# Two-layer graph attention on eight cores: a buffer of its own for the adjacency rows, two weight splits and the output bias ahead of the first norm, eight swapped tiles in every group

## The chip, the cores and the metric

The kernel runs on the eight cores of one Trainium2 chip. Each core computes two of the sixteen graphs and holds all the weights; the cores exchange nothing. The metric is the device time in microseconds of the slowest core. A core has TensorE (PE; its weight loads are listed as PEld), VectorE (DVE), ScalarE (ACT), GpSimd (POOL) and SyncE (SP), which here issues nearly all DMA transfers.

## The reference

Per graph, x is 512 nodes by 384 features and adj is 512 by 512. Two layers follow each other, each with 12 heads of 32 features, a residual and a layer norm (without scale and shift):

```python
# layer 0 (bias of the scores = adj + adj)
q = x @ Wq.T; k = x @ Wk.T; v = x @ Wv.T + bv                     # 12 heads of 32
scores = einsum('bqhd,bkhd->bhqk', q, k) * 384 ** -0.5 + (adj + adj)
p = softmax(where(row has a nonzero score, scores, -inf)); nan -> 0
x = layernorm(x + einsum('bhqk,bkhd->bqhd', p, v) @ Wo.T + bo)
# layer 1 (mask)
q = x @ Wq + bq; k = x @ Wk + bk; v = x @ Wv + bv
scores = einsum(q, k) / sqrt(32) + beta * adj;  scores = where(adj > 0, scores, -9e15)
x = layernorm(x + einsum(softmax(scores), v))
```

## The kernel before

**Units, groups, waves, slots.** A unit is one layer of one graph, written (layer, graph); a core runs (0, 0), (0, 1), (1, 0), (1, 1). A unit has three groups of four heads, a group has four waves (one for each chunk of 128 query rows), a wave has four slots, so a unit has 48 slots of one 128x512 tile of scores each. `place` says which chunk and head a slot holds. Every engine runs its own program in order, written out slot by slot; semaphores are the only ties. Side jobs (projections q, k, v; the output projection w; transposes x, r, n) hang on slots by the table SCHEDULES.

**A tile's way.** TensorE computes the scores (L944) four slots ahead into one of five PSUM banks. VectorE subtracts them from the bias and takes the row maximum (L1201), which frees the bank. ScalarE takes the exponential and the row sum (L1100). Then the probabilities have to be turned, with the keys on the partitions, in one of two ways. Either TensorE turns the tile (L953, four transposes into a work seat of PSUM, of which there are three) and ScalarE copies it to its home (L1107); or VectorE swaps it in 32x32 blocks (L1221, "swapped") and sixteen DMA transfers per group, `move_group` (L576), carry the blocks to `moved_probs`. At the slots of `weigh_slots` after a group, `weigh_turned` (L981) and `weigh_moved` (L994) multiply by the values, and ScalarE copies the sum out (L1119). In an ordinary group the first two tiles of each wave are swapped, eight in all. Group 1 of unit (0, 0) is "wide" (WIDE, L102): twelve of its sixteen tiles are swapped, each of its turned tiles goes to the one home per head in `turned_probs` (L208), its weighings have other slots, and the group before it is weighed two slots earlier (EARLY_SLOT). `turned_probs` is free again once the group before is weighed (L505 to L510).

**Weights.** Each weight is split into a high and a low part. Pieces 6, 7 and 8 are the v, q and k weights of layer 1 (L382), and land one after the other in the one buffer `raw`. `split_weight` (L635) is GpSimd's: it waits for the landing and for the last job that reads the old weight, writes the high part (L643) and the low part (L645). `load_raw_weight` (L530) is SP's: piece 7 waits until piece 6 is split, piece 8 until piece 7 is. The adjacency rows, two chunks of 128 at a time, land in `adj_raw`, which is a view of the same `raw` (L261); `make_bias` (L665) makes the score bias of them, for layer 1 a mask that `finish_bias` (L1183) completes on VectorE.

**The orders around the change.** In unit (0, 1), the last of layer 0, SP issues piece 6, the moves of group 0, pieces 7 and 8, the moves of group 1, the adjacency rows of the next unit, the moves of group 2 (L580 to L611). GpSimd (L743) places values, finds live rows, spreads the inverse sums, splits piece 6, makes the low part of the attention output (L684, three parts, each after ScalarE's high part), splits piece 7, inverts the deviations of the norm of unit (0, 0) for its four chunks (L704, L707), waits for that norm, splits piece 8, adds the output bias to the rows of graph 1 (L691), then makes the biases of the next unit. VectorE takes mean and variance (L1283) in slots 24, 25, 28, 28 and normalizes (L1288) in slots 26, 27, 29, 30; TensorE transposes the normalized rows (L860) in jobs x at slots 27, 28, 31, 33.

These are the lines that tie SP and GpSimd:

```python
if i > SECOND_PIECES:
    sp.wait_ge(w_pool_out.sem, i - FIRST_PIECES + 1)
load_weight(i)
```

Of the kernel before, what the change touches and what calls it, by code (L numbers as in the profile page):

```python
# [13 lines left out]
N, D, H = 512, 384, 12  # L14
# [14 lines left out]
DMA = 16  # L29
# [56 lines left out]
WIDE_WEIGH_AT = (6, 12, 14)  # L86

EARLY_SLOT = 4

# [12 lines left out]
WIDE = (1,)  # L102
# [41 lines left out]
def is_wide(unit, g):  # L144

    return nth_group(unit, g) in WIDE


# [25 lines left out]
def swap_slot(t):  # L174

    return t if t % GH in (0, 2) else t - 1


def swapped_chunks(unit, g, h):

    if is_wide(unit, g):
        return slice(1, C) if h < 2 else slice(0, C - 1)
    return slice(0, 2) if h < 2 else slice(2, C)


def turned_chunks(unit, g, h):

    if is_wide(unit, g):
        return slice(0, 1) if h < 2 else slice(C - 1, C)
    return slice(2, C) if h < 2 else slice(0, 2)  # L190


def run_of_swapped(unit, t):

    g, chunk, h = place(unit, t)
    chunks = swapped_chunks(unit, g, h)
# [3 lines left out]
def home_of_turned(unit, t):  # L200
# [6 lines left out]
    if is_wide(unit, g):  # L207
        return None, h  # L208
# [40 lines left out]
def two_layer_graph_attention(nc, x, x_turned, adj, wq0, wk0, wv0, bv0, wo0, bo0,  # L249
                              wq1, bq1, wk1, bk1, wv1, bv1, beta, out):  # L250
    with ExitStack() as ctx:
# [9 lines left out]
        adj_raw = raw[:, 0:2 * N].rearrange("p (c n) -> p c n", c=2)  # L261
# [27 lines left out]
        moved_probs = sb("moved_probs", [C, 3 * GH, C, HD])  # L289
# [132 lines left out]
        def weigh_slots(unit, g):  # L422
# [3 lines left out]
            its_slots = WIDE_WEIGH_AT if is_wide(unit, g) else WEIGH_AT  # L426
            return (EARLY_SLOT, *its_slots[1:]) if nth_group(unit, g) + 1 in WIDE else its_slots
# [97 lines left out]
        def _(sp):  # L525
# [10 lines left out]
            def load_adj(unit, half):  # L536
                if bias_out.begun(unit, 2 * half):
                    sp.wait_ge(bias_out.sem, bias_out.at(unit, 2 * half))
                sp.dma_start(adj_raw, nodes(adj, unit)[:, 2 * half:2 * half + 2, :]).then_inc(raw_loaded.sem, DMA)
# [25 lines left out]
            def move_group(unit, g):  # L565
# [7 lines left out]
                runs = slice(0, (3 if is_wide(unit, g) else 2) * GH)  # L573
                for a in range(C):
                    for kq in range(C):
                        sp.dma_start(moved_probs[HD * kq:HD * kq + HD, a, runs].rearrange("p r c q -> p (r c q)"),  # L576
# [3 lines left out]
            def unit(own, post, nxt):  # L580
# [19 lines left out]
                if switching:  # L600
                    load_raw_weight(7)
                    load_raw_weight(8)
# [28 lines left out]
        def _(pool):  # L631
# [33 lines left out]
            def make_bias(unit, c):  # L665
# [3 lines left out]
                last_wave = c // 2 * 2 + 1 if is_wide(before, G - 1) else c  # L669
                covered = GH * (WAVES - C + last_wave + 1)  # L670
# [72 lines left out]
            def unit(own, post, nxt):  # L743
# [13 lines left out]
                elif post.layer == 0:  # L757
                    find_live_rows(post)
# [49 lines left out]
        def _(pe):  # L808
# [156 lines left out]
            def turned_of(unit, g, kc, h):  # L965

                if is_wide(unit, g):
                    return turned_probs[:, kc, h]
# [5 lines left out]
            def weigh_turned(unit, g):  # L974
# [4 lines left out]
                for kc in range(C):  # L979
                    for h in range(GH):  # L980
                        mm = pe.matmul(sum_at(unit, g, h, turned_chunks(unit, g, h)),  # L981
# [437 lines left out]
```

## Time and profile before

| | us |
|---|---|
| median of 3 runs (281.83 to 283.28) | 282.09 |
| the profiled execution | 282.12 |
| its span on the slowest core, core 3 | 280.2 |
| spans of cores 0 to 7 | 278.5, 279.4, 279.8, 280.2, 278.1, 278.8, 280.0, 279.7 |
| busy on core 3: PE / DVE / ACT / POOL | 263.1 / 222.0 / 228.2 / 114.1 |

The span is the time from the first to the last instruction of a core. The chain of waits that ended last, followed back from the last instruction, lies on TensorE for 71% of the span, on SP's queue for 7%, on VectorE for 6% and on ScalarE for 6%. The granted TensorE clock is between 0.990 and 0.996 of full speed on all cores. Times within a profile count from the start of the core's span.

### The profile page before, as it was taken

The page shows a single profiled execution, that of the slowest core. Times are in us where ns is not written, and L with a number is a line of the kernel's source. Part 1 is how long each engine was busy: PE and PEld are TensorE (multiplying, and loading weights), DVE is VectorE, ACT ScalarE, POOL GpSimd, SP SyncE. Part 2 cuts the span into 40 slices and gives each one's busy share as a digit, 9 for nine tenths or more (in the row PEclk, how much of TensorE's full clock was granted, in tenths as well). Part 3 has the DMA queues.
Part 4 walks back from the last instruction along what each step waited for, and adds up shares of the span by engine and source line. Part 5 has one row for each costly group of instructions (what it writes and reads, how often), then busy time and mean ns, then how long its engine had stood idle before and what let it go on. Part 6 is the DMA issues. An engine that isn't in the chain of part 4 may idle for free.

```text
span 280.2 us, 6415 instructions; the slowest of 8 cores (278.1 to 280.2 us)
## 1 busy us (share of the span) xinstructions
PE 263.1 (94%) x2168; PEld 177.4 (63%) x2168; DVE 222.0 (79%) x587; ACT 228.2 (81%) x558; POOL 114.1 (41%) x106
## 2 busy tenths in 40 slices
PE   7999997999999999799999998999999999999990
PEld 7878673767575676477657556667767546545680
DVE  2183899998539899697588699986986899999683
ACT  4467997999759997679588889678978999989772
POOL 1399949020358441858555513210514501120142
PEclk9999999999999999999999999999999999999997
DMA  6976478399485376268047517306635807518403
GB/s 157 295 116 202 181 170 215 81 203 217 122 209 153 82 174 131 72 159 223 11 120 178 154 37 182 82 4 156 147 75 117 185 2 181 123 40 205 142 30 113
DMA packets 18688, 38.17 MB, mean 136 GB/s; under 512 B 4320, under 2 KB 10208, under 8 KB 18656
## 3 DMA queue, kind: packets, MB, share of 16 engines
q1 hardware_dynamic: 17712, 37.18, 54.2%
q10 hardware_dynamic: 944, 0.59, 0.9%
q8 instruction: 17, 0.28, 0.4%
q14 instruction: 15, 0.12, 0.1%
HBM read 12.06 MB, written 1.57 MB: 49 GB/s over the span
## 4 chain that ended last, share of the span: by engine, by line
PE 71%; SPq 7%; DVE 6%; ACT 6%; issue 4%; DMA 3%; POOL 2%; DVEq 0%; POOLq 0%; ACTq 0%
PE ps_work L819 26%; PE ps_s L944 13%; PE ps_work L953 12%; SPq L576 7%; PE ps_work L994 7%; PE ps_work L981 6%; ACT minus_s L1100 3%; DVE swapped L1221 2%; PE ps_s L917 2%; DMA raw<-in_L_gnn_Wq_dram 2%; POOL w_lo L645 1%; PE ps_work L860 1%; ACT turned_probs L1107 1%; DMA moved_probs<-swapped 1%; DVE stats L1302 1%
## 5 line engine op out<-in xcount | busy, mean ns | idle before, releaser
L1100 ACT ACTIVATE minus_s<-minus_s,minus_max 128x512 f32<-128x512 f32 x192 | 137.3, 718 | 16.6 <-DVE minus_max L1201 15.9
L1201 DVE CUSTOM_DVE_ANT_0 minus_s<-ps_s,bias 128x512 f32<-128x512 f32 x192 | 123.0, 681 | 28.8 <-PE ps_s L944 21.9
L1221 DVE STREAM_TRANSPOSE swapped<-minus_s 128x512 f32<-128x512 f32 x92 | 60.2, 688 | 3.3 <-ACT minus_s L1100 3.3
L953 PEld LDWEIGHTS ps_work<-ident,minus_s 128*128 128x128 f32 x384 | 42.9, 140 | 30.4 <-issue 17.9
L953 PE MATMUL ps_work<-ident,minus_s 128*128 128x128 f32 x384 | 58.0, 279 | 4.3 <-ACT minus_s L1100 2.9
L944 PE MATMUL ps_s<-k_sb,q_sb 32*128 32x512 f32 x384 | 58.0, 639 | 0.1
L1100 ACT ACTIVATION_READ_ACCUMULATOR minus_s<-minus_s,minus_max 128x1 f32 x192 | 37.0, 193 | 0.0
L1107 ACT ACTIVATE swapped<-ps_work 128x512 f32<-128x512 f32 x47 | 27.6, 588 | 4.7 <-PE ps_work L953 4.6
L1107 ACT ACTIVATE turned_probs<-ps_work 128x512 f32<-128x512 f32 x44 | 25.9, 589 | 1.8 <-PE ps_work L981 1.8
L680 POOL TENSOR_SCALAR bias<-raw 128x512 f32<-128x512 f32 x8 | 15.5, 1933 | 22.9 <-DMA raw<-in_adj_dram 14.5
L944 PEld LDWEIGHTS ps_s<-k_sb,q_sb 32*128 32x128 f32 x384 | 16.9, 182 | 9.7 <-issue 6.0
L994 PE MATMUL ps_work<-moved_probs,v_sb 128*32 128x256 f32 (+1 forms) x352 | 22.1, 392 | 0.7 <-DMA moved_probs<-swapped 0.7
L819 PE MATMUL ps_work<-xT_hi,w_hi 128*128 128x512 f32 x66 | 20.7, 422 | 0.0
L678 POOL TENSOR_TENSOR bias<-raw 128x512 f32<-128x512 f32 x8 | 8.3, 1046 | 30.0 <-DMA raw<-in_adj_dram 24.4
L981 PE MATMUL ps_work<-turned_probs,v_sb 128*32 128x256 f32 (+1 forms) x192 | 20.3, 364 | 0.0
L981 PE MATMUL ps_work<-swapped,v_sb 128*32 128x256 f32 x160 | 19.2, 382 | 0.0
L819 PE MATMUL ps_work<-xT_hi,w_lo 128*128 128x512 f32 x66 | 19.0, 396 | 0.0
L819 PE MATMUL ps_work<-xT_lo,w_hi 128*128 128x512 f32 x66 | 19.0, 396 | 0.0
L739 POOL TENSOR_TENSOR v_sb<-scratch,bv_row 128x512 f32<-128x512 f32 x12 | 15.1, 1290 | 7.1 <-ACT scratch L1071 7.1
L819 PEld LDWEIGHTS ps_work<-xT_hi,w_hi 128*128 128x128 f32 x66 | 11.0, 188 | 10.5 <-issue 3.8
L994 PEld LDWEIGHTS ps_work<-moved_probs,v_sb 128*32 128x32 f32 x352 | 10.3, 109 | 10.1 <-issue 2.5
L1201 DVE DVE_READ_ACCUMULATOR2_ANT minus_max<- 128x1 f32 x192 | 15.9, 83 | 0.0
(106 smaller groups left out, 367.4 us busy)
## 6 DMA issues: line engine op xcount, KB each, us to landing
moved_probs<-swapped SPq DMA_DIRECT2D x160, 128.0 KB, 2.4
raw<-in_adj_dram SPq DMA_DIRECT2D x7, 512.0 KB, 4.5
moved_probs<-swapped SPq DMA_DIRECT2D x16, 192.0 KB, 4.1
x_rows<-in_x_dram SPq DMA_DIRECT2D x2, 768.0 KB, 8.4
out_dram<-x_rows SPq DMA_DIRECT2D x7, 192.0 KB, 2.0
moved_probs<-in_x_turned_dram SPq DMA_DIRECT2D x3, 256.0 KB, 3.9
scratch<-in_x_turned_dram SPq DMA_DIRECT2D x1, 768.0 KB, 4.7
moved_probs<-in_L_gnn_Wv_dram SPq DMA_DIRECT2D x1, 576.0 KB, 9.2
```

The lines of the kernel that those rows point to most:

```text
L576: sp.dma_start(moved_probs[HD * kq:HD * kq + HD, a, runs].rearrange("p r c q -> p (r c q)"), swapped[HD * a:HD * a + HD, parity, kq, runs] ...
L680: pool.tensor_scalar(to, raw_rows, 0.0, MASKED, ALU.is_le, ALU.mult).then_inc(bias_masked.sem, 1)
L739: pool.tensor_tensor(v_sb[:, n % (G + 1)], v_new[:, :, cols], bv_row[:, unit.layer, None, cols].to_broadcast([P, C, P]), ALU.add).then_inc ...
L819: mm = pe.matmul(ps, s(t), m(t), start=(k == 0), stop=(k == len(terms) - 1))
L944: pe.matmul(ps_s[:, bank(unit, t), :], q_sb[rows, g, P * c:P * c + P], k_sb[rows, g, :], start=True, stop=True, tile_position=(HD * h, 0)) ...
L953: mm = pe.transpose(to[:, P * kc:P * kc + P], probs[:, t // GH % HELD, t % GH, P * kc:P * kc + P], ident[:])
L981: mm = pe.matmul(sum_at(unit, g, h, turned_chunks(unit, g, h)), value(nth_group(unit, g), kc, h), turned_of(unit, g, kc, h), start=(kc == ...
L994: mm = pe.matmul(to.rearrange("p (e a q) -> p e a q", e=runs, a=C), value(n, kc, h), of, start=(kc == 0), stop=(kc == C - 1))
L1100: act.activation(probs[:, t // GH % HELD, t % GH, :], minus_s[:, t // GH % HELD, t % GH, :], ACT.Exp, bias=minus_max[at], scale=-1.0, accu ...
L1107: act.activation(home(unit, t), turned_to(unit, t).rearrange("p (k q) -> p k q", k=C), ACT.Copy)\
L1201: dve.tensor_tensor_reduce(minus_s[:, t // GH % HELD, t % GH, :], ps_s[:, bank(unit, t), :], bias[:, chunk, :], -1.0, BIG, ALU.add, ALU.mi ...
L1221: dve.transpose(swapped[:, n % 2, :, run_of_swapped(unit, t)].rearrange("p k c q -> p c k q"), probs[:, t // GH % HELD, t % GH, :].rearran ...
```

## The change

The adjacency rows get a buffer of their own, `adj_raw`; `raw` then holds weights alone. Piece 6 is loaded in unit (0, 0), behind the vectors of layer 1. In unit (0, 1), SP issues the first adjacency rows of unit (1, 0) and pieces 7 and 8 ahead of the moves of group 0, and GpSimd splits piece 6 at the head of its unit, piece 7 where 6 was, piece 8 where 7 was; the output bias comes behind piece 8, ahead of the inverse deviations. The wide group and all that belongs to it go; `moved_probs` becomes a third smaller. Comments in the excerpt say where a part belongs.

```diff
-WIDE_WEIGH_AT = (6, 12, 14)
-EARLY_SLOT = 4
-WIDE = (1,)
...
 def place(unit, t):
     g, wave = t // (GH * C), t // GH % C
-    if is_wide(unit, g):
-        h = (t + (1, 2, 0, 3)[wave]) % GH
-        return g, wave // 2 * 2 + (wave + h) % 2, h
     return g, wave, (t + wave // 2 * 2) % GH
...
 def swapped_on_dve(unit, t):
     g = t // (GH * C)
-    return moves(unit, g) and t % GH < (3 if is_wide(unit, g) else 2)
+    return moves(unit, g) and t % GH < 2
...
 def home_of_turned(unit, t):
...
-    if is_wide(unit, g):
-        return None, h
     return (None, 2 * h + chunk - 2) if h < 2 else (region, 2 * GH + 2 * (h - 2) + chunk)
...
-        adj_raw = raw[:, 0:2 * N].rearrange("p (c n) -> p c n", c=2)
+        adj_raw = sb("adj_raw", [2, N])
-        moved_probs = sb("moved_probs", [C, 3 * GH, C, HD])
+        moved_probs = sb("moved_probs", [C, 2 * GH, C, HD])
...
             # weigh_slots
-            its_slots = WIDE_WEIGH_AT if is_wide(unit, g) else WEIGH_AT
-            return (EARLY_SLOT, *its_slots[1:]) if nth_group(unit, g) + 1 in WIDE else its_slots
+            return WEIGH_AT
...
             # SP, unit
+                if nxt is not None:
+                    load_adj(nxt, 0)
                 if switching:
-                    sp.wait_ge(bias_out.sem, bias_out.at(own, C))
-                    load_raw_weight(6)
-                elif nxt is not None:
-                    load_adj(nxt, 0)
+                    load_raw_weight(7)
+                    load_raw_weight(8)
                 move_group(own, 0)
                 if starting:
                     sp.wait_ge(w_pool_out.sem, 4)
                     load_xin(1)
                     load_vectors()
-                if switching:
-                    load_raw_weight(7)
-                    load_raw_weight(8)
+                    load_raw_weight(6)
                 move_group(own, 1)
...
                 if nxt is not None:
-                    if switching:
-                        sp.wait_ge(w_pool_out.sem, 7)
-                        load_adj(nxt, 0)
                     load_adj(nxt, 1)
...
             # GpSimd, unit
                 elif post.layer == 0:
+                    if switching:
+                        split_weight(6)
                     find_live_rows(post)
                     pool.wait_ge(v_placed.sem, v_placed.at(own, G))
                     for g in range(G):
                         spread_inverse(post, g)
                     if switching:
-                        split_weight(6)
+                        split_weight(7)
                     for g in range(G):
                         att_lo_part(post, g)
                     if switching:
-                        split_weight(7)
+                        split_weight(8)
+                        add_output_bias(own)
...
                         invert_deviation(post, c, c + 1, c + 1)
...
-                if switching:
-                    pool.wait_ge(normed.sem, normed.at(post, C))
-                    split_weight(8)
-                    add_output_bias(own)
                 if nxt is not None:
                     for c in range(C):
                         make_bias(nxt, c)
...
             # TensorE, weigh_moved
-                n, runs = nth_group(unit, g), 3 if is_wide(unit, g) else 2
+                n = nth_group(unit, g)
...
             # VectorE, unit
-                        if swapped_on_dve(own, t) and swap_slot(t) == slot:
+                        if swapped_on_dve(own, t) and t - t % 2 == slot:
                             swap(own, t)
```

`swapped_chunks`, `turned_chunks`, `run_of_swapped`, `turned_of`, `move_group` and the waits for the last chunk in `make_bias` and `maxima` lose their cases for a wide group in the same way.

## Rows read from the trace of the kernel before

**Rows 1.** Spans of the cores: us from first to last instruction, clock.

```profile
core 2: 279.8 us, clock 0.995
core 3: 280.2 us, clock 0.994
core 6: 280.0 us, clock 0.994
```

**Rows 2.** Stretches of core 3: us, then busy time by engine, granted clock, DMA share, GB/s.

```profile
38.05:55.78 17.73, 16.22 (x144) 10.02 (x143) 16.95 (x45) 15.55 (x41) 7.22 (x9) 1.00 0.66 156
110.26:118.27 8.01, 6.27 (x65) 4.00 (x64) 5.13 (x16) 5.22 (x13) 6.44 (x6) 1.00 0.12 30
129.05:149.40 20.35, 20.35 (x158) 13.65 (x158) 15.73 (x38) 15.49 (x37) 10.89 (x6) 1.00 0.44 115
```

**Rows 3.** Timelines of TensorE, cores 1, 2, 3, 6, 7: start, us, instruction, [idle before].

```profile
116.95 0.52 PE L860 MATMUL ps_work<-ident,x_rows 128*128 128x128 f32 x3 [0.80 <-DVE x_rows L1288]
...
116.32 0.52 PE L860 MATMUL ps_work<-ident,x_rows 128*128 128x128 f32 x3 [0.27 <-DVE x_rows L1288]
...
117.75 0.52 PE L860 MATMUL ps_work<-ident,x_rows 128*128 128x128 f32 x3 [1.74 <-DVE x_rows L1288]
...
117.20 0.52 PE L860 MATMUL ps_work<-ident,x_rows 128*128 128x128 f32 x3 [1.25 <-DVE x_rows L1288]
...
116.60 0.52 PE L860 MATMUL ps_work<-ident,x_rows 128*128 128x128 f32 x3 [0.42 <-DVE x_rows L1288]
```

**Rows 4.** Timeline of VectorE, core 3, slots 24 to 26.

```profile
112.11 0.18 DVE L1283 BATCH_NORM_AGGREGATE mean_var<-stats 128x2 f32<-128x6 f32 x1
...
114.05 0.56 DVE L1234 BATCH_NORM_STATS2 stats<-x_rows 128x6 f32<-128x384 f32 x1
117.12 0.48 DVE L1288 TENSOR_SCALAR x_rows<-x_rows,mean_var,rstd 128x384 f32<-128x384 f32 x1 [2.52 <-POOL rstd L707]
```

**Rows 5.** Timeline of GpSimd, core 3, unit (0, 1).

```profile
76.95 3.76 POOL L739 TENSOR_TENSOR v_sb<-scratch,bv_row 128x512 f32<-128x512 f32 x3
...
100.60 1.30 POOL L684 TENSOR_TENSOR xT_lo<-oT,xT_hi 128x512 fp32r<-128x512 f32 x1 [0.41 <-ACT xT_hi L1092]
111.26 2.11 POOL L643 TENSOR_TENSOR w_hi<-raw,one_col 128x1152 fp32r<-128x1152 f32 x1 [9.36 <-DMA raw<-in_L_gnn_Wq_dram]
113.45 2.65 POOL L645 TENSOR_TENSOR w_lo<-raw,w_hi 128x1152 fp32r<-128x1152 f32 x1
...
116.50 0.58 POOL L707 TENSOR_TENSOR rstd<-var_eps,pow_col 128x1 f32<-128x1 f32 x1
...
128.51 3.51 POOL L691 TENSOR_TENSOR x_rows<-x_rows,bo_row 128x1536 f32<-128x1536 f32 x1
```

**Rows 6.** Timeline of SP's queue, core 3: start and us of the issuing.

```profile
54.47 14.00 SPq L576 DMA_DIRECT2D moved_probs<-swapped  x16
...
84.97 0.57 SPq L528 DMA_DIRECT2D raw<-in_L_gnn_Wv_dram  x1
94.26 11.18 SPq L576 DMA_DIRECT2D moved_probs<-swapped  x16
```

**Rows 7.** Timeline of GpSimd, core 6: the split of piece 6.

```profile
91.13 2.11 POOL L643 TENSOR_TENSOR w_hi<-raw,one_col 128x1152 fp32r<-128x1152 f32 x1 [2.09 <-DMA raw<-in_L_gnn_Wv_dram]
```

**Rows 8.** DMA issues on the page: count, KB each, median us to landing.

```profile
moved_probs<-swapped SPq DMA_DIRECT2D x160, 128.0 KB, 2.4
...
oT<-in_L_gnn_Wk_dram SPq DMA_DIRECT2D x1, 384.0 KB, 10.8
```

**Rows 9.** Timeline of TensorE, core 3.

```profile
46.36 0.63 PE L953 MATMUL ps_work<-ident,minus_s 128*128 128x128 f32 x4 [1.51 <-ACT minus_s L1100]
...
50.44 1.52 PE L944 MATMUL ps_s<-k_sb,q_sb 32*128 32x512 f32 x8
...
83.83 0.60 PE L953 MATMUL ps_work<-ident,minus_s 128*128 128x128 f32 x4
84.36 1.14 PE L944 MATMUL ps_s<-k_sb,q_sb 32*128 32x512 f32 x8
...
113.49 1.93 PE L994 MATMUL ps_work<-moved_probs,v_sb 128*32 128x256 f32 x32
```

More of the change, by code:

```diff
@@ L141, in nth_group @@
     return G * (B * unit.layer + unit.graph) + g
-def is_wide(unit, g):
-    return nth_group(unit, g) in WIDE
 def bank(unit, t):
@@ L170, in swapped_on_dve, with swapped_chunks, turned_chunks @@
     g = t // (GH * C)
-    return moves(unit, g) and t % GH < (3 if is_wide(unit, g) else 2)
-def swap_slot(t):
-    return t if t % GH in (0, 2) else t - 1
-def swapped_chunks(unit, g, h):
-    if is_wide(unit, g):
-        return slice(1, C) if h < 2 else slice(0, C - 1)
+    return moves(unit, g) and t % GH < 2
+def swapped_chunks(h):
     return slice(0, 2) if h < 2 else slice(2, C)
-def turned_chunks(unit, g, h):
-    if is_wide(unit, g):
-        return slice(0, 1) if h < 2 else slice(C - 1, C)
+def turned_chunks(h):
     return slice(2, C) if h < 2 else slice(0, 2)
@@ L195, in run_of_swapped @@
     g, chunk, h = place(unit, t)
-    chunks = swapped_chunks(unit, g, h)
+    chunks = swapped_chunks(h)
     return (chunks.stop - chunks.start) * h + chunk - chunks.start
@@ L538, in load_adj @@
                     sp.wait_ge(bias_out.sem, bias_out.at(unit, 2 * half))
-                sp.dma_start(adj_raw, nodes(adj, unit)[:, 2 * half:2 * half + 2, :]).then_inc(raw_loaded.sem, DMA)
+                sp.dma_start(adj_raw[:], nodes(adj, unit)[:, 2 * half:2 * half + 2, :]).then_inc(raw_loaded.sem, DMA)
             def load_xin(graph):
@@ L572, in move_group @@
                     sp.wait_ge(o_ready.sem, o_ready.at(unit, 2 * g))
-                runs = slice(0, (3 if is_wide(unit, g) else 2) * GH)
+                runs = slice(0, 2 * GH)
                 for a in range(C):
                     for kq in range(C):
-                        sp.dma_start(moved_probs[HD * kq:HD * kq + HD, a, runs].rearrange("p r c q -> p (r c q)"),
+                        sp.dma_start(moved_probs[HD * kq:HD * kq + HD, a].rearrange("p r c q -> p (r c q)"),
                                      swapped[HD * a:HD * a + HD, parity, kq, runs].rearrange("p r c q -> p (r c q)"))\
@@ L668, in make_bias @@
                 before = unit.before()
-                last_wave = c // 2 * 2 + 1 if is_wide(before, G - 1) else c
-                covered = GH * (WAVES - C + last_wave + 1)
+                covered = GH * (WAVES - C + c + 1)
                 if maxed.begun(before, covered):
@@ L980, in weigh_turned @@
                     for h in range(GH):
-                        mm = pe.matmul(sum_at(unit, g, h, turned_chunks(unit, g, h)),
+                        mm = pe.matmul(sum_at(unit, g, h, turned_chunks(h)),
                                        value(nth_group(unit, g), kc, h), turned_of(unit, g, kc, h),
@@ L991, in weigh_moved @@
                     for h in range(GH):
-                        of = moved_probs[:, :, runs * h:runs * h + runs, kc].rearrange("p a e q -> p e a q")
-                        to = sum_at(unit, g, h, swapped_chunks(unit, g, h))
-                        mm = pe.matmul(to.rearrange("p (e a q) -> p e a q", e=runs, a=C), value(n, kc, h), of,
+                        of = moved_probs[:, :, 2 * h:2 * h + 2, kc].rearrange("p a e q -> p e a q")
+                        to = sum_at(unit, g, h, swapped_chunks(h))
+                        mm = pe.matmul(to.rearrange("p (e a q) -> p e a q", e=2, a=C), value(n, kc, h), of,
                                        start=(kc == 0), stop=(kc == C - 1))
@@ L1194, in maxima @@
                 if t % GH == 0 and g == 0:
-                    last_chunk = max(place(unit, n)[1] for n in range(t, t + GH))
-                    dve.wait_ge(bias_out.sem, bias_out.at(unit, last_chunk + 1))
+                    dve.wait_ge(bias_out.sem, bias_out.at(unit, chunk + 1))
                 if t % GH == 0 and swap_out_until(unit, t):
```

3 lines of the change are left out of this document (removed).

## The prediction

> **What bounds the kernel now.** I read the spans of all cores first: the two latest are core 3 (280.2 us) and core 6 (280.0), with core 2 close behind at 279.8 [rows 1]. Then the stretches of core 3. TensorE is busy in nearly all of them; the exception in the middle of the kernel is the 8 us from 110.26 to 118.27, slots 24 to 27 of unit (0, 1), where it is busy for 6.27 us of 8.01 and no other engine is full either [rows 2]. TensorE's own order names the wait: it sits idle 1.74 us until VectorE has normalized the first rows (L1288), which it transposes in L860. The same wait is 1.25 us on core 6, 0.80 on core 1, 0.42 on core 7 and 0.27 on core 2; cores 0, 4 and 5 show no idle time in front of that line [rows 3].
>
> Backward from there: VectorE took the first rows' variance at 112.11 (L1283) and was through with its other work at 114.6, but waited 2.52 us, until 117.12, for the inverse deviation [rows 4]. GpSimd delivers it, and was in split_weight(7): it had waited 9.36 us, to 111.26, for weight piece 7, then split it in 2.11 + 2.65 us, and came to the first inverse deviation (0.9 us for its two steps) right after that [rows 5]. Piece 7 was late because SP could issue it only behind the sixteen moves of a group, which run from 94.26 to 105.44 and start when the transposes they copy are done [rows 6]. The chain is: moves on SP, piece 7, GpSimd, VectorE, TensorE.
>
> One thing decides what this is worth. The time is that of the slowest core, and the stall is not what makes core 2 late: 279.8 us with 0.27 us of it. Subtracting from every core's span its own stall leaves core 0 at 278.5, core 1 at 278.6, core 2 at 279.5, core 3 at 278.5, core 4 at 278.1, core 5 at 278.8, core 6 at 278.8, core 7 at 279.3.
>
> **The change, part by part.** The sum is made against the profiled execution: 282.12 us, of which 280.2 are the span and 1.9 lie around it; the median of the runs is 282.09, so the two agree within 0.03.
>
> *Weights on SP and GpSimd.* The split of piece 6 moves to the head of unit (0, 1), ahead of find_live_rows. It costs 2.11 + 2.65 = 4.8 us. The three values of GpSimd before it end at 76.95 + 3.76 = 80.7, so it is through by 85.5 at the latest. What stands behind it has time until 98.0: the last att_lo_part begins at 100.60, when ScalarE lets it, and two parts of 1.30 come before it [rows 5]. The split of piece 6 that stood in between is gone, and the split of piece 7 takes its place. Piece 7 is issued when split 6 ends, at 85.5 or earlier, much as piece 6 was (84.97). The slowest core, core 6, began to split piece 6 at 91.13, 6.2 us after that [rows 6, 7]. So piece 7 lands by 91.7 and is split by 96.5, 1.5 us before the limit: cost zero, covered by GpSimd's wait for ScalarE. Piece 8 is issued right then (97.1) and lands by 103.3; its split ends at 108.1, the output bias (3.51 us) at 111.6. The variance comes at 112.11 and VectorE has other work until 114.6; the inverse deviation takes 0.9. GpSimd is free 0.5 us before it is asked and 2.1 before it matters [rows 4, 5]. The stall disappears: minus 1.74 us on core 3, and on the slowest core of the chip 280.2 - 279.5 = 0.7. The split of piece 8 and the bias also no longer stand in front of the masks of layer 1; but after the first norm TensorE is busy 20.35 of 20.35 us (129.05 to 149.40) [rows 2], so that is worth zero.
>
> *What is queued behind it.* SP now waits for split 7 before it can issue piece 8, and the sixteen moves of group 0 stand behind both. They started at 94.26; with split 7 ending between 94 and 96.5 they start between 94.8 and 97.1. They take 11.2 us to issue and 2.4 to land: all are there between 108.4 and 110.7. TensorE wants them at 113.49, in slot 26 [rows 6, 8, 9]: 2.8 us of slack at the worse end. Piece 8 is in the queue ahead of them, 576 KB; the moves are 2048 KB in 11.2 us, 183 KB per us, so it holds them up by 3.1 us if they pass strictly one behind the other, and by nothing if they share. I take the cost as zero, since even 3.1 us bring the early end of the range only to 111.5; the late end, 113.8, is 0.3 us too late, and stays in the range.
>
> The Trainium skill states in "DMA: Bandwidth & Descriptors", section "Queues, rings and completion order", that every DMA engine takes descriptors in ring order and that one issuer's copies share one ring on each engine. By that rule the late end, with its 0.3 us of stall, is the likelier one for a slow core, and the sum would be 281.9 instead of 281.6; no stretch of the trace has a weight in front of moves, so no row bears it out.
>
> *Eight swapped tiles in group 1 of unit (0, 0).* VectorE loses four transposes, TensorE gains four turns, ScalarE four copies. A turn takes 0.53 us until the scores behind it start (83.83 to 84.36), so TensorE gets 4 x 0.53 = 2.1 us more. Against that stand two delays of the wide layout. The copy of its first turned tile waits until group 0 is weighed, as all turned tiles share one home per head, and TensorE sat idle 1.51 us behind it. And one row of scores took 1.52 instead of 1.14 us [rows 9], with VectorE busy 16.95 of 17.73 us [rows 2]: it freed the banks late. With eight swapped tiles the first copies have a home of their own and VectorE has slack. 2.1 - 1.5 - 0.4 = +0.2 us. The bounds: -0.3, if ScalarE's smaller lag helps in the next waves, and +2.1, if no idle time is given back. I take +0.2, since both refunds come from the layout itself. The weighing costs the same, 512 columns per head and chunk of keys either way. The moves of this group carry a third less (they took SP 14.00 us from 54.47 [rows 6]); TensorE didn't wait for them, and what their earlier end brings in earlier, the second half of the adjacency rows, is followed on GpSimd by values that come late anyway. The load of piece 6 in unit (0, 0) falls into the gap of SP before 54.47.
>
> **Sum:** 282.1 - 0.7 + 0.2 = **281.6 us**.
>
> **Rivals.** A. The whole stall pays: 282.1 - 1.7 + 0.2 = 280.6. For it: the two slowest cores are those with the largest stall. Against: cores 2 and 7 are nearly as late with almost none [rows 1, 3], and would have to be so by accident of this execution.
>
> B. Slower: piece 7 lands late and holds SP. The place is SP's wait for split 7, ahead of piece 8 and the sixteen moves; in slot 26 TensorE then waits for the moves, and at the output projection for the low parts. It decides against the change from 0.5 us of new stall on a late core. If piece 7 takes as long as the slowest weight load of the kernel (10.8 us instead of 6.2 [rows 8]), it lands at 96.3, the moves at 115.3, and TensorE waits 1.8 us; and the last low part comes 3.1 us late, which is the larger: 281.6 + 3.1 = 284.7. Half of that delay, 1.5 us, gives 283.1, the value I take. For it: the 512 KB of adjacency rows now stand ahead of piece 7. Against: they can be issued at once behind the moves before them, and those 10.8 us are from the start, when everything loads.
>
> C. The four turns cost their full 2.1 us, because TensorE's idle time only moves within a group in which ScalarE is busy 15.55 of 17.73 us [rows 2]: 282.1 - 0.7 + 2.1 = 283.5.
>
> D. The change doesn't do what it says: GpSimd is still in split 8 or the bias when the deviation matters. That needs piece 8 to land after 105.4 (114.6 - 0.9 - 3.5 - 4.8), 2.1 us later than worked out. The stall stays: 282.1 + 0.2 = 282.3.
>
> **How the numbers follow.** Forecast 0.50 (its own range 281.0 to 282.2), A 0.16, B 0.16, C 0.11, D 0.07. A measurement of this kernel can tell about 0.5%, 1.4 us, from no change: faster means below 280.7, slower above 283.5. Faster is A with the edge of the forecast, 0.18. Slower is half of C and the worse half of B, 0.14. The rest, 0.68, is within. The range takes in A and B and nearly reaches C: 280.5 to 283.2.
>
> **What would show it.** Right: no idle time in front of L860 on any core; GpSimd's 9.36 us wait for a weight gone; slots 24 to 27 of unit (0, 1) in about 6.3 us instead of 8.01 on core 3; slowest span near 279.7; slots 16 to 31 of unit (0, 0) within 0.5 us of 17.73. Wrong: L994 waiting for moves in slot 26, or L819 for a low part (B); slots 16 to 31 above 19 us (C); VectorE waiting for the deviation in slot 26 (D); the slowest span down by 1.5 us or more (A).

## The result, and the profile after

The changed kernel took 281.35 us (median of 13 runs), the kernel before 282.38 (13 runs); the ratio of the two is 0.9955, 95% interval 0.9938 to 0.9973. It was timed twice more, each time beside the kernel before on the same chip: 0.9976 (0.9957 to 0.9995) and 0.9958 (0.9932 to 0.9983). In microseconds of 282.1 that is -1.27, -0.68 and -1.18, about -1.0 on average. The forecast was 281.6, or -0.5. Some executions run slow, with a lower granted clock on some cores (the profiled one of the first timing took 504.08 us, with one core at 0.554), and the ratios, and every median and mean from here on, leave them out. The rows below are those of the second timing's profile, which took 281.35 us.

The slowest core has now a span of 279.3 us, where [rows 1] had 280.2:

```profile
core 0: 279.2 us, clock 0.994
core 1: 279.3 us, clock 0.991
core 7: 279.1 us, clock 0.993
```

The stretches that answer to [rows 2], on core 1 (us, then busy time of PE, PEld, DVE, ACT, POOL, granted clock, DMA share, GB/s):

```profile
38.11:56.05 17.94, 17.77 (x159) 11.33 (x159) 15.82 (x42) 17.80 (x47) 8.18 (x8) 1.00 0.82 202
110.28:116.36 6.08, 6.08 (x65) 4.02 (x64) 5.73 (x17) 4.83 (x12) 1.59 (x4) 1.00 0.02 4
129.05:149.40 20.35, 20.35 (x158) 13.69 (x157) 14.59 (x38) 15.40 (x37) 6.93 (x5) 1.00 0.30 79
```

Slots 24 to 27 of unit (0, 1) take 6.08 us instead of 8.01, and TensorE is busy in all of them. The third stretch is as it was: 20.35 of 20.35. The first is the group that lost its wide layout: 17.94 us instead of 17.73, and its full engines have changed places, VectorE down from 16.95 to 15.82, ScalarE up from 15.55 to 17.80.

TensorE on core 1 after the change, the rows that answer to [rows 3] and the last of [rows 9]:

```profile
113.51 1.93 PE L960 MATMUL ps_work<-moved_probs,v_sb 128*32 128x256 f32 x32
115.38 0.66 PE L921 MATMUL ps_work<-ident,minus_s 128*128 128x128 f32 x4
115.87 0.49 PE L828 MATMUL ps_work<-ident,x_rows 128*128 128x128 f32 x3
116.29 1.14 PE L912 MATMUL ps_s<-k_sb,q_sb 32*128 32x512 f32 x8
```

The transposes of the normalized rows (L828 now) follow the turn with nothing in brackets behind them; no core of this profile has idle time there. The moved tiles (L960) are there in time as well.

The timelines of GpSimd and of SP's queue on core 1 show the new order, to be held against [rows 5] and [rows 6]:

```profile
77.84 2.12 POOL L613 TENSOR_TENSOR w_hi<-raw,one_col 128x1152 fp32r<-128x1152 f32 x1
80.04 2.64 POOL L615 TENSOR_TENSOR w_lo<-raw,w_hi 128x1152 fp32r<-128x1152 f32 x1
...
89.12 2.11 POOL L613 TENSOR_TENSOR w_hi<-raw,one_col 128x1152 fp32r<-128x1152 f32 x1
91.31 2.66 POOL L615 TENSOR_TENSOR w_lo<-raw,w_hi 128x1152 fp32r<-128x1152 f32 x1
97.69 2.52 POOL L653 TENSOR_TENSOR xT_lo<-oT,xT_hi 128x512 fp32r<-128x512 f32 x2 [3.71 <-ACT xT_hi L1058]
100.62 1.29 POOL L653 TENSOR_TENSOR xT_lo<-oT,xT_hi 128x512 fp32r<-128x512 f32 x1 [0.41 <-ACT xT_hi L1058]
101.87 2.11 POOL L613 TENSOR_TENSOR w_hi<-raw,one_col 128x1152 fp32r<-128x1152 f32 x1
104.06 2.65 POOL L615 TENSOR_TENSOR w_lo<-raw,w_hi 128x1152 fp32r<-128x1152 f32 x1
106.66 3.51 POOL L660 TENSOR_TENSOR x_rows<-x_rows,bo_row 128x1536 f32<-128x1536 f32 x1
112.39 0.23 POOL L673 TENSOR_SCALAR var_eps<-mean_var 128x1 f32<-128x1 f32 x1 [2.22 <-DVE mean_var L1248]
```

```profile
82.71 0.37 SPq L503 DMA_DIRECT2D raw<-in_L_gnn_Wq_dram  x1
94.00 0.37 SPq L503 DMA_DIRECT2D raw<-in_L_gnn_Wk_dram  x1
94.47 11.31 SPq L551 DMA_DIRECT2D moved_probs<-swapped  x16
```

The wait of 9.36 us for piece 7 is gone: GpSimd is free at 110.2 and then waits 2.22 us for VectorE's variance, the reverse of [rows 4]. Piece 7 is issued at 82.71 and the moves behind piece 8 at 94.47, against 94.26 in [rows 6].

Every timed execution has the spans of all eight cores. From these come two means over the executions of one timing: the span of the mean core, which tells the pace, and that of the slowest core, which has the scatter between cores in it as well. In the second timing:

| | executions | mean core | slowest core |
|---|---|---|---|
| before | 28 | 279.25 | 280.47 |
| changed | 11 | 278.68 | 279.64 |
| piece 7 alone ahead (below) | 7 | 278.51 | 279.06 |
| narrow group alone (below) | 12 | 279.42 | 280.78 |

The stalls of [rows 3] and the three cores without one make a mean of (0.80 + 0.27 + 1.74 + 1.25 + 0.42) / 8 = 0.56 us; the mean core fell by 0.57. That the two agree so well is partly luck. The stall rows hold only the idle time in front of the first transposes, in one execution. Over slots 24 to 31 the cores needed 11.0 to 13.0 us before and 11.0 after, 0.80 us less in the mean, and the mean core gained 0.74 us where piece 7 alone was moved (the third line of the table); the changed kernel gives some of that back elsewhere, as the experiments show.

### The profile page after: what moved, and what is told of

Its sections match the earlier page's. It is cut to its first block, busy times and chain, and to the rows that moved or that the text cites. A ratio compares the mean times of both kernels' runs of the same rounds, so it can differ in the third digit from the quotient of the medians.

```text
span 502.0 us, 6450 instructions; the slowest of 8 cores (421.4 to 502.1 us)
## 1 busy us (share of the span) xinstructions
PE 493.1 (98%) x2184; PEld 272.6 (54%) x2184; DVE 221.9 (44%) x583; ACT 239.8 (48%) x562; POOL 113.8 (23%) x106
## 4 chain that ended last, share of the span: by engine, by line
PE 98%; ACT 0%; DVE 0%; issue 0%; POOL 0%; POOLq 0%; DVEq 0%
PE ps_work L787 34%; PE ps_work L921 19%; PE ps_s L912 19%; PE ps_work L960 8%; PE ps_work L947 8%; PE ps_s L885 2%; PE ps_work L975 2%; PE ps_work L871 1%; PE ps_work L828 1%; PE ps_s L921 1%; PE ps_work L867 1%; PE ps_work L890 1%; PE ps_work L804 1%; PE ps_work L808 1%; PE ps_work L806 1%; ACT x_rows L1131 0%
## 5 line engine op out<-in xcount | busy, mean ns | idle before, releaser
L921 PE MATMUL ps_work<-ident,minus_s 128*128 128x128 f32 x400 | 107.9, 451 | 0.0
L921 PEld LDWEIGHTS ps_work<-ident,minus_s 128*128 128x128 f32 x400 | 68.5, 191 | 69.6 <-issue 55.6
L912 PE MATMUL ps_s<-k_sb,q_sb 32*128 32x512 f32 x384 | 97.6, 1135 | 0.0
L960 PE MATMUL ps_work<-moved_probs,v_sb 128*32 128x256 f32 x352 | 42.6, 664 | 0.0
L947 PE MATMUL ps_work<-turned_probs,v_sb 128*32 128x256 f32 x176 | 42.4, 665 | 0.0
L947 PE MATMUL ps_work<-swapped,v_sb 128*32 128x256 f32 x176 | 42.4, 675 | 0.0
L787 PE MATMUL ps_work<-xT_hi,w_lo 128*128 128x512 f32 x66 | 35.3, 675 | 0.0
L787 PE MATMUL ps_work<-xT_lo,w_hi 128*128 128x512 f32 x66 | 35.3, 661 | 0.0
L1073 ACT ACTIVATE turned_probs<-ps_work 128x512 f32<-128x512 f32 x44 | 25.9, 588 | 10.3 <-PE ps_work L921 10.3
L649 POOL TENSOR_SCALAR bias<-adj_raw 128x512 f32<-128x512 f32 x8 | 15.4, 1931 | 67.5 <-DVE minus_max L1166 48.9
L787 PEld LDWEIGHTS ps_work<-xT_lo,w_hi 128*128 128x128 f32 x66 | 20.2, 306 | 10.9 <-issue 10.3
L960 PEld LDWEIGHTS ps_work<-moved_probs,v_sb 128*32 128x32 f32 x352 | 14.5, 145 | 21.1 <-issue 21.1
```

The costliest lines, as they stand in the source:

```text
L649: pool.tensor_scalar(to, raw_rows, 0.0, MASKED, ALU.is_le, ALU.mult).then_inc(bias_masked.sem, 1)
L787: mm = pe.matmul(ps, s(t), m(t), start=(k == 0), stop=(k == len(terms) - 1))
L912: pe.matmul(ps_s[:, bank(unit, t), :], q_sb[rows, g, P * c:P * c + P], k_sb[rows, g, :], start=True, stop=True, tile_position=(HD * h, 0)) ...
L921: mm = pe.transpose(to[:, P * kc:P * kc + P], probs[:, t // GH % HELD, t % GH, P * kc:P * kc + P], ident[:])
L947: mm = pe.matmul(sum_at(unit, g, h, turned_chunks(h)), value(nth_group(unit, g), kc, h), turned_of(unit, g, kc, h), start=(kc == 0), stop= ...
L960: mm = pe.matmul(to.rearrange("p (e a q) -> p e a q", e=2, a=C), value(n, kc, h), of, start=(kc == 0), stop=(kc == C - 1))
```

## The experiments

**The changed kernel once more**, unaltered.

> The changed kernel itself, for a profile that can be laid beside the one of before. Forecast of the prediction: no idle time in front of the transposes of the normalized rows on any core, GpSimd's 9.4 us wait for a weight gone, slots 24 to 27 of unit (0, 1) in about 6.3 us instead of 8.0 on the late cores, slots 16 to 31 of unit (0, 0) within 0.5 us of 17.7. If the gain of the slowest core came from the wide group instead, the stall would still be there and slots 16 to 31 would be about 1 us shorter. Ratio to before: 0.995 to 0.998.

Measured: 281.35 us beside 282.28, the ratio 0.9976 given above. The stall is gone and slots 16 to 31 did not become shorter, so the gain does not come from the wide group.

**The narrow group alone.** The kernel before with eight swapped tiles in group 1 of unit (0, 0), its weights in the old order:

```diff
-WIDE = (1,)
+WIDE = ()
```

> Before with eight swapped tiles in every group and nothing else of the change. By my sum it costs 0.2 us (four turns at 0.53 us, less 1.5 and 0.4 us of idle time given back), so the ratio is 1.001, and the stall in front of the normalized rows stays. Rival: the turns at full price, plus 2.1 us, 1.007. Other rival: the wide layout was itself a loss, with up to 1 us to gain, 0.997.

Measured: 282.88 us, 1.0014 (0.9998 to 1.003), and the mean core 0.17 us later. TensorE, cores 0 and 2:

```profile
116.49 0.52 PE L860 MATMUL ps_work<-ident,x_rows 128*128 128x128 f32 x3 [0.40 <-DVE x_rows L1288]
...
117.07 0.52 PE L860 MATMUL ps_work<-ident,x_rows 128*128 128x128 f32 x3 [0.60 <-DVE x_rows L1288]
```

The stall is still there, also on cores 5 (0.62 us) and 7 (0.55), while core 3 has none this time: it changes cores from execution to execution. The layout takes no part in removing it, and by itself brings nothing. The means and the ratio put its loss at 0.2 to 0.4 us, and the interval allows anything up to 0.8; the 2.1 us of rival C are excluded.

One part of this loss can be seen at the very end of the kernel. The rows below are TensorE's last turns and the issue of the last store, core 0, first before, then with the narrow group:

```profile
267.54 1.04 PE L953 MATMUL ps_s<-ident,minus_s 128*128 128x128 f32 x8
275.65 0.37 ACTq L1168 DMA_DIRECT2D out_dram<-x_rows  x1
```

```profile
269.03 1.04 PE L953 MATMUL ps_s<-ident,minus_s 128*128 128x128 f32 x8
277.28 0.37 ACTq L1168 DMA_DIRECT2D out_dram<-x_rows  x1
```

From the one to the other pass 8.11 us and 8.25 us. In the four profiles of this study with the wide group it is 8.10 to 8.12 us on all 32 cores, in nine with a narrow one 8.24 to 8.30 on all 72, and from the same turns to the end of the span 10.96 against 11.16 us in the mean. Nothing that the edit names stands in that stretch, so why it grew stays open.

**Piece 7 alone ahead of the moves.** The kernel before with one line moved; `adj_raw` still a view of `raw`, pieces 6 and 8, split 8, the bias and the wide group where they were:

```diff
 load_raw_weight(6)
+load_raw_weight(7)
 ...
 move_group(own, 0)
 ...
-load_raw_weight(7)
 load_raw_weight(8)
```

> Before with one line moved: SP issues weight piece 7 ahead of the moves of group 0 in unit (0, 1), not behind them; the wide group, the shared buffer and GpSimd's order stay. If the stall is made by piece 7 behind sixteen moves, and by that alone, it disappears: the first inverse deviation comes some 5 us earlier, TensorE has no idle time in front of the normalized rows, and the time falls by 0.7 to 1.3 us, ratio 0.995 to 0.998, as much as the whole change. If the early split of pieces 6 and 8 or the early output bias matter too, it gains less than the whole change.

Measured: 280.92 us (280.76 to 281.25, 7 runs), 0.9949 (0.9931 to 0.9967). SP's queue and GpSimd, core 1:

```profile
94.23 0.37 SPq L528 DMA_DIRECT2D raw<-in_L_gnn_Wq_dram  x1
95.12 10.93 SPq L576 DMA_DIRECT2D moved_probs<-swapped  x16
106.12 0.53 SPq L528 DMA_DIRECT2D raw<-in_L_gnn_Wk_dram  x1
```

```profile
101.26 2.11 POOL L643 TENSOR_TENSOR w_hi<-raw,one_col 128x1152 fp32r<-128x1152 f32 x1
103.45 2.65 POOL L645 TENSOR_TENSOR w_lo<-raw,w_hi 128x1152 fp32r<-128x1152 f32 x1
111.78 0.23 POOL L704 TENSOR_SCALAR var_eps<-mean_var 128x1 f32<-128x1 f32 x1 [5.68 <-DVE mean_var L1283]
```

Piece 7 is split right behind the last low part, with no wait, and GpSimd then waits 5.68 us for the variance. From slot 0 of unit (0, 1) to slot 0 of unit (1, 0) the kernel before needs 67.2 to 69.2 us by core; this kernel and the changed one need 67.1 on all eight. One moved line carries the whole gain. In the timings in which it stood beside the other two, this kernel was ahead of both: the mean core gained 0.74 us on the kernel before, and the slowest 1.4.

**512 KB more in front of the moves.** The changed kernel with one more load of adjacency rows, into a buffer that nothing reads, issued ahead of the moves of group 0 of unit (0, 1):

```diff
+pad = sb("pad", [2, N])
 ...
+sp.dma_start(pad[:], nodes(adj, own)[:, 0:2, :]).then_inc(padded.sem, DMA)
 move_group(own, 0)
```

> The changed kernel with one more load of 512 KB of adjacency rows, into a buffer that nobody reads, on SP right ahead of the moves of group 0 in unit (0, 1). If the moves pass strictly behind what is queued ahead of them, they land 2.5 to 2.8 us later than in the changed kernel; with the slack of 2 to 3 us that I worked out TensorE then waits in slot 26 for 0 to 1 us on the late cores, and the ratio to the changed kernel is 1.000 to 1.003. If they share the engines with it, they land less than 1 us later and nothing is lost.

Measured: 281.30 us, 0.997 (0.9946 to 0.9995), like the changed kernel (281.35). What moved is the landing of the sixteen moves. Their rows in the transfers of `moved_probs` from 92 us on, core 1, for the kernel before, the changed one and this one:

```profile
L576 SPq DMA_DIRECT2D moved_probs<-swapped x16: 512/576/1851, 94.4 to 104.9; - x16
DMA to landing us min/median/max: 2.3/2.4/3.7
```

```profile
L551 SPq DMA_DIRECT2D moved_probs<-swapped x16: 512/579/1714, 94.5 to 105.2; - x16
DMA to landing us min/median/max: 2.4/3.9/4.8
```

```profile
L553 SPq DMA_DIRECT2D moved_probs<-swapped x16: 513/578/1547, 94.3 to 105.0; - x16
DMA to landing us min/median/max: 3.5/5.3/5.7
```

On core 1, piece 8 (576 KB) in front adds 1.5 us to the median, and 512 KB more another 1.4. The cores differ: over all eight the medians are 2.4 to 2.5 us before, 3.7 to 5.4 in the changed kernel and 5.0 to 6.5 here, with means of 2.4, 4.3 and 5.8. So neither expectation holds as it stands: the added 1.5 us lie between those of transfers that share (below 1) and those that pass strictly one behind the other (2.5 to 2.8). The delay stays hidden even so. On core 1 the last move is there by 105.0 + 5.7 = 110.7, and TensorE takes the tiles at 112.9; the closest is core 0, with 112.2 and 113.5. In the kernel with piece 7 alone ahead, with 576 KB in front as well, the medians are 2.9 to 4.1 us. The changed kernel's other profile, of the last timing, has 2.9 to 5.1, so these figures hold to about 1 us.

**Piece 7 ahead and the narrow group.** The two edits together:

```diff
 (as in the kernel with piece 7 alone ahead)
-WIDE = (1,)
+WIDE = ()
```

> Before with piece 7 issued ahead of the moves (as in w7_ahead) and with eight swapped tiles in every group: what is left of the whole change is then only the buffer of its own and the order of splits 6 and 8 and of the bias. In the traces TensorE's way from slot 4 of unit (0, 0) to slot 0 of unit (0, 1) took 54.8 us with eight swapped tiles and 54.9 to 55.0 with the wide group, so the wide group is worth nothing: ratio to before 0.995 to 0.997, as w7_ahead and as the whole change. Rival: the wide group is worth something that the slower median of narrow_only (282.9) shows, 0.3 to 0.6 us; then this one comes out at 0.997 to 0.999, and w7_ahead stays faster than both.

Measured: 282.30 us, 0.9992 (0.9962 to 1.0021). The median is 1.0 us under that of the kernel before, but several executions took 284 to 285.5 us and carry the ratio up. The mean core gained 0.57 us (279.74 to 279.17), as in the changed kernel; the slowest gained 0.5 in the mean (281.48 to 280.99), with a wide scatter. The theory, a wide group worth nothing, misses; what came is the rival, or more than it. In the profile the slowest is core 5, 281.0 us, with this row of TensorE in unit (0, 0):

```profile
50.60 1.93 PE L994 MATMUL ps_work<-moved_probs,v_sb 128*32 128x256 f32 x32 [1.31 <-DMA moved_probs<-swapped]
```

That is the weighing of moved tiles of group 0, in slot 26, waiting for the last of sixteen moves. What the moves need from issue to landing, on core 5 before and here:

```profile
DMA to landing us min/median/max: 2.4/2.8/3.3
```

```profile
DMA to landing us min/median/max: 3.6/4.0/5.4
```

The wait comes on single cores only, and nearly only without the wide group: over all profiles of this study such a wait stands on 12 of 56 cores in the seven with a narrow group that kept slot 26 (0.18 to 1.98 us), and on 1 of 32 in the four with the wide one (0.60 us). The changed kernel has it on core 0 (0.32 us) and core 3 (0.26). TensorE does not come earlier with the narrow group: where nothing holds it, it reaches this weighing 22.9 us after slot 4, and 22.7 with the wide one. What differs is the landing: on ten of the twelve cores the last move takes 4.0 to 6.0 us from issue to landing, where with the wide group it takes 2.5 to 3.3 on every core, and it is issued no later. Why it takes longer stays open.

**Split 8 and the bias back behind the norm.** The changed kernel without that step:

```diff
 if switching:
     split_weight(7)
 ...
-split_weight(8)
-add_output_bias(own)
 ...
+pool.wait_ge(normed.sem, normed.at(post, C))
+split_weight(8)
+add_output_bias(own)
```

> The changed kernel with the split of piece 8 and the output bias back behind the norm of unit (0, 0), as before. If only piece 7 was late, this costs nothing: no idle time in front of the normalized rows, the mask of layer 1 late again on VectorE (about 3 us, beside a full TensorE), ratio as the changed kernel, 0.995 to 0.998. If the early split of piece 8 and the early bias carry part of the gain, it is lost: 0.999 to 1.000.

Measured: 282.10 us, 0.9975 (0.9947 to 1.0003); the mean core 0.65 us earlier than that of the kernel before in the same timing, against 0.57 for the whole change in the second timing. No core has a stall in front of the transposes. Putting this work ahead of the first norm brings nothing that can be measured, and costs nothing.

**The tail.** In slot 40 of unit (1, 1) TensorE waits, on every core of the profiles so far, for the last moves (0.3 to 1.6 us; 0.69 to 1.46 in the kernel before). Two kernels weigh these tiles one slot later, once on top of the kernel with piece 7 alone ahead, once on top of the changed one:

```diff
-LAST_WEIGH_AT = (5, 8, 9)
+LAST_WEIGH_AT = (5, 9, 10)
 ...
-("m", "own", 0, 41)
+("m", "own", 0, 42)
```

> w7_ahead, and in the last unit the weighing of the moved tiles of group 1 one slot later (41 instead of 40, its copy in slot 42, job m 0 in slot 42). In the changed kernel all eight cores wait in slot 40 for the last moves, 0.3 to 1.4 us, and the core that waits longest is nearly the slowest of the chip. If these waits are what now sets the slowest core, then 1.0 us of late weighing and 0.5 us of turning go ahead of the wait and it disappears: minus 0.8 to 1.3 us more, ratio 0.990 to 0.993. If the chain behind it (row sums, norm, store) sets the end, the later sum of group 1 holds it up: no gain or a loss, 0.995 to 0.998.

> The changed kernel with the same later weighing in the last unit as w7_tail. Expected as w7_tail within 0.001, if the rest of the change is worth nothing beside piece 7.

Measured: 284.27 us, 1.004 (1.0015 to 1.0065), and 285.62, 1.008 (1.0039 to 1.0121): a loss, where a gain or at worst the time without this edit was expected, and the two are not within 0.001 of each other. TensorE on core 6, first with piece 7 alone ahead:

```profile
260.95 1.93 PE L994 MATMUL ps_work<-moved_probs,v_sb 128*32 128x256 f32 x32 [1.63 <-DMA moved_probs<-swapped]
```

then with the later weighing, on core 6, its timeline and its stretch behind the wait (the clock is the third figure from the end):

```profile
262.10 1.93 PE L994 MATMUL ps_work<-moved_probs,v_sb 128*32 128x256 f32 x32
266.11 0.66 PE L953 MATMUL ps_work<-ident,minus_s 128*128 128x128 f32 x4 [2.07 <-ACT oT L1119]
...
268.17 1.94 PE L1009 MATMUL ps_work<-swapped,v_sb 128*32 128x128 f32 x32
```

```profile
266.05:269.50 3.45, 3.39 (x40) 2.97 (x44) 1.49 (x3) 1.30 (x4) 1.27 (x1) 0.62 0.02 5
```

and on core 1 of the same execution:

```profile
265.55 0.66 PE L953 MATMUL ps_work<-ident,minus_s 128*128 128x128 f32 x4 [2.08 <-ACT oT L1119]
...
267.01 1.08 PE L1009 MATMUL ps_work<-swapped,v_sb 128*32 128x128 f32 x32
```

```profile
266.05:269.50 3.45, 3.45 (x56) 3.08 (x55) 1.84 (x5) 2.64 (x7) 1.28 (x1) 1.00 0.02 5
```

The wait for the moves is gone, and in its place stands one of 2.07 us, on all eight cores, for ScalarE's copy of the product (L1119), which in the new order comes behind four other instructions of ScalarE. On core 6 the granted clock is 0.62 in the stretch behind that idle time, which is mostly the lower of the two levels (1.2 and 2.4 GHz), and 32 matmuls take 1.94 us instead of 1.08. Core 1 waited as long and kept its clock. From TensorE's last scores to its last turns, a stretch of 9.5 to 10.3 us in the kernel before, the nine cores of the two later-weighing profiles that kept the clock need 11.2 us and the seven that did not (two, then five) 12.8. The new wait costs 1.3 us, and the clock behind it another 1.6 where it falls; the second kernel has more such cores. So the wait for the last moves is the cheaper of the two, and it isn't what to attack in this way.

**Who is ahead, and slot 26.** The last timing set the kernel with piece 7 alone ahead and the changed kernel side by side again, and put the weighings of group 0 of unit (0, 0) one slot later in the changed kernel and in the one with piece 7 ahead and a narrow group:

```diff
+FIRST_WEIGH_AT = (6, 11, 12)
 ...
 # weigh_slots
+if nth_group(unit, g) == 0:
+    return FIRST_WEIGH_AT
```

> The kernel with piece 7 alone ahead of the moves (the wide group kept), timed once more beside the changed kernel. Theory: both have the same TensorE pace from slot 0 of unit (0, 1) to slot 0 of unit (1, 0), 67.1 us on every core, and the changed kernel has a small handicap in slot 26 of unit (0, 0), where single cores wait 0.3 us for moved tiles. Then this one is 0.9951 of the kernel before and 0.1 to 0.6 us under the changed kernel. Rival: the difference seen between them so far is scatter of the slowest core; then they agree within 0.3 us and change places.

> The changed kernel, unaltered. Theory: 0.996 to 0.998 of the kernel before, 0.1 to 0.6 us over the kernel with piece 7 alone ahead of the moves. Rival (scatter): within 0.3 us of it.

> The changed kernel with the weighings of group 0 of unit (0, 0) one slot later (slots 27 and 28 instead of 26 and 27). Theory: the waits of single cores in slot 26 for moved tiles (0.3 us on two cores of the changed kernel) are gone, as the weighing comes 1.2 us later, nothing else waits for it, and the time is that of the kernel with piece 7 alone ahead of the moves. Rival: the waits go but are not what sets the slowest core, and the time stays that of the changed kernel. A third: the turned tiles of group 1 that need the homes of group 0 wait for the later weighing and the time grows by up to 1.2 us.

> Piece 7 alone ahead of the moves, no wide group, and the weighings of group 0 of unit (0, 0) one slot later. Without the last edit this kernel stood at 0.9992 of the kernel before, with 1.31 us of waiting in slot 26 on its slowest core. Theory: that wait is the whole price of dropping the wide group; now it is within 0.3 us of the kernel with piece 7 alone ahead of the moves and the group wide. Rival: dropping the wide group costs elsewhere, and it stays at 0.999.

Measured, with the means over the executions of each:

| | us | ratio, interval | mean core | slowest core |
|---|---|---|---|---|
| before | 283.98 | | 280.07 | 282.08 |
| piece 7 alone ahead | 282.67 | 0.9948, 0.9912 to 0.9983 | 279.39 | 280.71 |
| changed | 283.16 | 0.9958, 0.9932 to 0.9983 | 279.41 | 281.09 |
| changed, slot 27 | 282.85 | 0.9958, 0.9926 to 0.999 | 279.56 | 281.11 |
| piece 7 ahead, narrow, slot 27 | 283.67 | 0.9968, 0.9943 to 0.9993 | 279.77 | 281.43 |

Piece 7 alone and the changed kernel have the same mean core (0.02 us apart); the first is 0.4 us ahead on the slowest, as it was 0.6 in the second timing. That is within the 0.1 to 0.6 us of the theory, and the order is the same both times, but the intervals of the ratios overlap, so scatter is not ruled out. The later weighing did take the waits for moved tiles away, on all sixteen cores, and put another in their place on every one of them:

```profile
49.49 0.63 PE L925 MATMUL ps_work<-ident,minus_s 128*128 128x128 f32 x4 [0.33 <-ACT minus_s L1070]
```

This is core 1 of the changed kernel with slot 27: a turn waits for ScalarE's exponential, and the other cores have 0.30 to 0.31 there. The mean core is 0.15 us later and the slowest is where it was. With piece 7 ahead and the narrow group the mean core gains 0.30 us on the kernel before, where the wide group gains 0.68. So the waits of slot 26 are not the whole price of the narrow group, as the theory had it: without them the kernel still needs 55.1 us from slot 4 to the next unit, where the wide group has 54.9, and has its longer end. But the edit puts one wait in the place of another, so what those of slot 26 cost the slowest core stays open. The third expectation, a loss of up to 1.2 us, is bounded at some 0.3 us.

The full weight order with the wide group kept wasn't tried; it would need the buffer for the adjacency rows on top of the larger `moved_probs`.

## Why the prediction was right, and where a term was off

The time, the range and the likeliest case held, and the mechanism is the one that the prediction named. Its two terms did not hold so well: moving piece 7 alone gained 1.4 to 1.5 us in the time where 0.7 was taken, and the narrow group took back 0.3 to 0.8 us where 0.2 was taken (0.4 in the kernel that has it alone). The forecast of -0.5 is half of the -1.0 that came, and it is that near in part because one error made up for some of the other.

*The chain.* Held. Moves, piece 7, GpSimd, VectorE, TensorE is the chain, since issuing piece 7 ahead of the moves is alone enough to end the stall, and a kernel without that keeps it.

*Times on GpSimd and SP.* Held, and mostly on the safe side of what was allowed: split 6 ends at 82.7 (85.5 at the latest), split 7 at 94.0 (94 to 96.5), GpSimd is free at 110.2 (111.6). Piece 7 takes 6.0 to 6.8 us to land on the eight cores, where 6.2 was taken. (That figure set core 6's split against core 3's issue in [rows 6, 7]; on core 6 alone it is 5.9.) Without the adjacency rows in front, in the kernel with piece 7 alone ahead, it takes 4.0 to 6.1, so they may hold it a little, but nowhere near the 10.8 us of rival B. Rival D would have needed piece 8 to land after 105.4; it lands by 100.8 on all cores.

*Minus 0.7 for the stall.* The right mechanism, and half of the size. The working subtracted each core's own stall within one execution and came to a slowest span of 279.5. The kernel with piece 7 alone ahead measures this term by itself: the slowest core fell by 1.4 us in both timings (280.47 to 279.06, and 282.08 to 280.71) and the mean core by 0.7. The term tied the stall to cores 3 and 6 of one execution, with core 2 late for other reasons. But over 28 executions of the kernel before the mean spans of the eight cores lie between 279.0 and 279.4 us, so none of them is late by itself. The stall changes cores, and it adds to what makes a core late: without it the slowest core lies 0.5 us above the mean one instead of 1.2 in the second timing. That piece is nearer to the 1.7 us of rival A than to the 0.7 of the forecast. Rival A as a time, 280.6, isn't reached in any of the three timings of the changed kernel; the kernel with piece 7 alone comes nearest to it (280.9).

*Plus 0.2 for the four turns.* This held in its own stretch (17.94 instead of 17.73 us), and the idle time of 1.51 us is not there any more. Its working named VectorE as the engine that frees the banks late; it is ScalarE that fills the group now (17.80 of 17.94 us). Three things it missed. From slot 4 of unit (0, 0) to slot 0 of unit (0, 1) the kernels need the same where no core waits in slot 26: 54.8 us now, 54.9 before. The next group gives the 0.2 back, for this row of the kernel before (core 3) has no idle time any more:

```profile
68.93 0.80 PE L819 MATMUL ps_work<-w_hi,xT_hi 128*128 128x384 f32 x3 [0.25 <-ACT q_sb L1086]
```

And the working looked for the cost in the group itself. It lies in the weighing of the group before, where on single cores the last move lands too late (slot 26), and in the last stretch of the kernel, which is 0.14 us longer on every core up to the last store. In the mean of the profiled cores these are 0.1 us less up to the next unit, 0.15 for the waits and 0.2 at the end: together 0.2, where the mean core of the narrow group alone is 0.17 later. On the time, the changed kernel is 0.4 to 0.6 us behind the one with piece 7 alone on the slowest core, and 0.0 to 0.2 behind on the mean core; how much of that is the wait of slot 26 stays open. Rival C, 2.1 us, is excluded.

*The moves behind piece 8.* Zero was taken for the time, from a delay of 0 to 3.1 us. The time was zero, the delay 1.1 to 3.0 us by core in this profile, 1.9 in the mean: less than one transfer strictly behind the other would give, but on core 7 nearly that. The rule of the Trainium skill ("DMA: Bandwidth & Descriptors", "Queues, rings and completion order": descriptors are taken in ring order, and one issuer's copies share a ring on each engine) is borne out in kind by the landings of 2.4, 4.3 and 5.8 us in the mean of the cores, which grow with what stands in the queue. The result that the prediction drew from it, 0.3 us of stall and 281.9 us, did not come, since the last move lands by 109.2 us on every core, at least 4 us before TensorE takes the tiles.

*The bias and split 8.* Zero, as forecast; taking the step back changed nothing beyond the interval, some 0.8 us either way.

## What to carry to other kernels

When a load stands in an issuing queue behind a long run of small transfers (here sixteen, 11 us of issuing) and a slow engine needs a head start on what it brings, move that one load in front, and look only at when the transfers behind it are wanted; try it ahead of the buffers and layouts that would allow more. Average such a stall over the cores and over more than one execution; here the mean core gained about that average (0.7 us), and the slowest core twice as much (1.4), as the stall had also spread the cores. A wait of TensorE for a transfer may be the cheapest place for the time; before work is put one slot later to remove it, look at what its result then stands behind on the next engine.

## What the runs showed of the hardware

Transfers of 128 KB within the core's memory land 2.4 us after issue in the median. With 576 KB queued in front of sixteen of them by the same issuer the medians of the eight cores are 3.7 to 5.4 us in the changed kernel (2.9 to 5.1 in its other profile) and 2.9 to 4.1 with piece 7 alone ahead; with 512 KB more they are 5.0 to 6.5. I had expected a delay of up to 3.1 us for the first of these.

An idle time of 2.07 us on TensorE had a second price on some cores only: the clock behind it was granted at 0.62 on core 6 and stayed at 1.00 on core 1, with the same wait in the same slot. On the first this cost 0.86 us on a single row (1.94 instead of 1.08 us for 32 matmuls). Of the sixteen cores of the two kernels with this wait, seven lost their clock behind it, and each of these 1.6 us. It can happen behind a wait in slot 26 too: on core 1 of the changed kernel with the later tail, 1.98 us of waiting were followed by a weighing of 3.37 instead of 1.93 us.
